# A selective scan's prefix state as a weighted sum, its scan over the own tokens only

**Trace summary.** The page is one execution under the profiler, slowest core; times in us unless marked ns, Lnnn a source line. Parts: engine busy times, 40 slices in busy tenths (PEclk is TensorE's granted clock), DMA queues, the critical chain, the costliest instruction groups (busy, mean ns, idle before and its releaser), DMA issues. The chain is left out here.

```text
span 621.2 us, 6637 instructions; the slowest of 8 cores (614.3 to 621.2 us)
## 1 busy us (share of the span) xinstructions
PE 482.2 (78%) x1934; PEld 302.2 (49%) x1934; DVE 505.4 (81%) x1129; ACT 344.5 (55%) x566; POOL 407.5 (66%) x179
## 2 busy tenths in 40 slices
PE   2599699999799797999599896887768999450026
PEld 0377477775556454555455563344334445340015
DVE  4696753432899698899899999999988987499997
ACT  2322322225889899789989788888654421230003
POOL 0645523300999797798799897999999990097000
PEclk9999799999799798999799998999889999675559
DMA  7997613201423332137426675366114530000001
GB/s 209 336 333 187 222 42 101 69 0 52 145 93 86 80 91 68 42 113 236 169 82 223 221 238 194 134 198 192 45 45 140 169 104 1 0 2 1 1 1 69
DMA packets 25384, 73.50 MB, mean 118 GB/s; under 512 B 4019, under 2 KB 4659, under 8 KB 24260
## 3 DMA queue, kind: packets, MB, share of 16 engines
q1 hardware_dynamic: 25348, 73.07, 37.0%
HBM read 71.98 MB, written 1.08 MB: 118 GB/s over the span
## 5 line engine op out<-in xcount | busy, mean ns | idle before, releaser
L953 POOL TENSOR_TENSOR vy<-u_sb,bbc 128x1024 f32<-128x1024 f32 x128 | 301.3, 2387 | 63.9 <-DVE u_sb L1079 37.3
L1089 DVE TENSOR_TENSOR_SCAN hring<-bank_pair,vy 128x512 f32<-128x512 f32 x256 | 292.8, 1205 | 21.4 <-POOL vy L953 8.9
L794 ACT ACTIVATE bank_pair<-dt_sb,alog 128x512 f32<-128x512 f32 x256 | 176.3, 689 | 57.9 <-DVE hring L1089 56.1
L512 PE MATMUL bank<-tmp,idn 128*128 128x512 f32 x220 | 112.6, 637 | 2.9 <-DVE zth L1106 2.2
L498 PE MATMUL bank<-idn,hring 128*128 128x128 f32 x512 | 73.5, 290 | 43.5 <-DVE hring L1089 43.4
L403 PE MATMUL bank<-hT_part,w_parts 128*128 128x512 f32 x384 | 99.7, 416 | 4.2 <-POOL hT_part L912 3.7
L498 PEld LDWEIGHTS bank<-idn,hring 128*128 128x128 f32 x512 | 60.9, 148 | 79.9 <-DVE hring L1089 73.2
L403 PEld LDWEIGHTS bank<-hT_part,w_parts 128*128 128x128 f32 x384 | 73.6, 194 | 27.6 <-issue 6.1
L770 ACT ACTIVATE tmp<-bank,ccm 128x512 f32<-128x512 f32 x110 | 74.2, 675 | 3.6 <-PE bank L498 3.6
L905 POOL TENSOR_TENSOR w_parts<-wring,w_parts 128x1024 fp32r<-128x1024 f32 x16 | 38.5, 2415 | 56.5 <-DVE w_parts L1024 36.6
L581 PE MATMUL bank<-wring,z_sb 128*128 128x512 f32 x128 | 59.0, 609 | 1.6 <-DMA wring<-in_w_out 1.6
(11 more groups left out here) (156 smaller groups left out, 530.9 us busy)
## 6 DMA issues: line engine op xcount, KB each, us to landing
wring<-in_w_in SPq DMA_DIRECT2D x32, 512.0 KB, 4.7
wring<-in_w_mod SPq DMA_DIRECT2D x32, 512.0 KB, 6.1
bbc<-b_rows SPq DMA_DIRECT2D x63, 256.0 KB, 3.6
dt_sb<-in_w_mod_cols SPq DMA_DIRECT2D x8, 1024.0 KB, 14.1
wring<-in_w_out SPq DMA_DIRECT2D x16, 512.0 KB, 4.3
vy<-in_x SPq DMA_DIRECT2D x4, 512.0 KB, 8.5
u_sb<-in_x SPq DMA_DIRECT2D x1, 1024.0 KB, 11.9
z_sb<-in_x_proj SPq DMA_DIRECT2D x1, 768.0 KB
```

The lines of the kernel that those rows point to most:

```text
L512: pe.matmul(ps[2 + tt][:], idn[:], weighed(step, tt), start=(n == 0), stop=(n == N - 1 or step == PE_SUMS - 1)).then_inc(s["acc_done"], 1)
L794: act.activation(ps[6 + i % 2][:], dt_sb[:, kt, :], ACT.Exp, scale=alog[:, kt, n:n + 1]).then_inc(s["da_ready"], 1)
L953: pool.tensor_tensor(vy[:, i % VR:i % VR + 2], u_sb[:, kt % UR:kt % UR + 2], b, ALU.mult).then_inc(s["v_ready"], 1)
L1089: dve.tensor_tensor_scan(hring[:, i % HR], ps[6 + i % 2][:], vslot(i), 0.0, ALU.mult, ALU.add).then_inc(s["scan_done"], 1)
```

**Starting point.**

| what | value |
|---|---|
| median of 3 runs | 626.97 us (622.49 to 628.6) |
| profiled execution, span of the slowest core | 621.2 us |
| VectorE busy | 505.4 us (81%) |
| TensorE busy | 482.2 us (78%) |
| GpSimd busy | 407.5 us (66%), of this 301.3 us in line 953, 128 instructions |
| ScalarE busy | 344.5 us (55%), of this 176.3 us in line 794, 256 decays |

**Computes.**

```python
def step(h, inp):
    x_t, dt_t, B_t, C_t = inp
    dA = jnp.exp(dt_t[..., None] * A)
    dBx = dt_t[..., None] * B_t[:, None, :] * x_t[..., None]
    h = dA * h + dBx
    y = jnp.einsum('bdn,bn->bd', h, C_t)
    return (h, y)
...
dt = jax.nn.softplus(dt + dt_bias[None, :, None])
A = -jnp.exp(A_log)
```

**Patch.** The state at the end of the prefix is computed as a weighted sum: the product at token t counts with exp(A · sum of the time steps later than t). These sums come from a scan over the time steps in reversed order, once for each of the 16 channel tiles; they are written over the prefix half of `xc_sb`, which is no longer needed once u is made. One ScalarE instruction per tile still makes 512 exponentials: of the sums for the prefix, of the time steps for the own tokens. `tensor_tensor_reduce` on VectorE then multiplies 256 of them by 256 products and sums them into a column of `hend`, which is the initial value of a scan over the 256 own tokens. The ring of states has 12 slots of 256 columns in place of 8 of 512. The rates are held between two bounds instead of one, and `W_branch` has a buffer of its own.

```diff
-HR, VR, UR, BR, WR = 8, 6, 8, 4, 5
+HR, VR, UR, BR, WR = 12, 6, 8, 4, 5
+ER = 4
...
-        hring = sb("hring", [P, HR, T])
+        hring = sb("hring", [P, HR, TM])
+        wbr = sb("wbr", [P, C // P, C])
+        sb("spare", [P, 2 * TM])
...
-        xc_sb = sb("xc_sb", [P, KD, T])
-        dt_sb = sb("dt_sb", [P, KD, T])
+        xd_sb = sb("xd_sb", [P, 2, KD, T])
+        xc_sb, dt_sb = xd_sb[:, 0], xd_sb[:, 1]
...
+        def time_steps_of(kt):
+
+            halves_of_all = xd_sb[:].rearrange("p a k (h t) -> p (a k h) t", h=2)
+            return halves_of_all[:, 2 * kt:2 * kt + 2 * KD + 2:2 * KD + 1]
...
-                    sp.wait_ge(s["u_done"], KD // 2)
-                    sp.dma_start(wbr, W_branch).then_inc(s["ffn_in"], 16)
+                    sp.dma_start(wbr[:], W_branch).then_inc(s["ffn_in"], 16)
...
-                                          hring[:, (GK * step + j) % HR, M0 + tt * P:M0 + (tt + 1) * P], idn[:])
+                                          hring[:, (GK * step + j) % HR, tt * P:(tt + 1) * P], idn[:])
...
-                act.wait_ge(s["u_done"], (kt + tiles) // 2)
+                act.wait_ge(s["later_ready"], kt + tiles)
...
-                act.activation(ps[6 + i % 2][:], dt_sb[:, kt, :], ACT.Exp, scale=alog[:, kt, n:n + 1]).then_inc(s["da_ready"], 1)
+                act.activation(ps[6 + i % 2][:].rearrange("p (h t) -> p h t", h=2), time_steps_of(kt), ACT.Exp, scale=alog[:, kt, n:n + 1]).then_inc(s["da_ready"], 1)
...
-            own.mark(ts(alog[:], alog[:], A_LEAST, -1.0, ALU.max, ALU.mult))
+            own.link(ts(alog[:], alog[:], A_LEAST, A_MOST, ALU.max, ALU.min))
+            own.mark(ts(alog[:], alog[:], -1.0, None, ALU.mult))
...
                 dve.tensor_tensor(u_sb[:, kt % UR:kt % UR + 2], dt_sb[:, kt:kt + 2], xc_sb[:, kt:kt + 2], ALU.mult).then_inc(s["u_done"], 1)
-
-            def scan(i):
-                step = i // GK
+                dve.wait_ge(s["u_done"], kt // 2 + 1)
+                dve.memset(xc_sb[:, kt:kt + 2, M0 - 1:M0], 0.0)
+                for i in range(kt, kt + 2):
+                    dve.tensor_tensor_scan(xc_sb[:, i, M0 - 2::-1], one[:].to_broadcast([P, M0 - 1]), dt_sb[:, i, M0 - 1:0:-1], 0.0,
+                                           ALU.mult, ALU.add).then_inc(s["later_ready"], 1)
+
+            def end_state(i):
+
                 if i % 2 == 0:
                     dve.wait_ge(s["v_ready"], i // 2 + 1)
                 dve.wait_ge(s["da_ready"], i + 1)
+                decays = ps[6 + i % 2][:, 0:M0]
+                dve.tensor_tensor_reduce(decays, decays, vslot(i)[:, 0:M0], 1.0, 0.0, ALU.mult, ALU.add,
+                                         accum_out=hend[:, i % ER:i % ER + 1]).then_inc(s["end_ready"], 1)
+
+            def scan(i):
+                step = i // GK
+                end_state(i)
                 if i >= HR:

                     dve.wait_ge(s["h_turned"], MT * ((i - HR) // GK + 1))
-                dve.tensor_tensor_scan(hring[:, i % HR], ps[6 + i % 2][:], vslot(i), 0.0, ALU.mult, ALU.add).then_inc(s["scan_done"], 1)
+                dve.wait_ge(s["end_ready"], i + 1)
+                dve.tensor_tensor_scan(hring[:, i % HR], ps[6 + i % 2][:, M0:T], vslot(i)[:, M0:T], hend[:, i % ER:i % ER + 1],
+                                       ALU.mult, ALU.add).then_inc(s["scan_done"], 1)
```

More of the change, by code:

```diff
@@ L33 @@
 G_MIN = 0.25
-A_LEAST = 1e-24
+A_LEAST, A_MOST = 1e-24, 3e38
 RESET = 1e28
@@ L190, in build @@
         gcol = sb("gcol", [P, 4])
+        hend = sb("hend", [P, ER])
+        one = sb("one", [P, 1])
         ps = [ctx.enter_context(nc.psum_tensor(f"bank{i}", [P, T], F32)) for i in range(6)]
@@ L200, in build @@
             b_st c_turned c_done dt_mm dt_done u_done dt_ready b_in0 b_in1 b_in2 b_in3 da_ready v_ready
-            scan_done h_turned sum_done z_mm z_ev mod_mm mod_ev z_silu y_turned gate_read gate_done out_mm
+            scan_done end_ready later_ready h_turned sum_done z_mm z_ev mod_mm mod_ev z_silu y_turned gate_read gate_done out_mm
             xres_in ga_ready gb_ready var2_ready rstd2_ready h2_done ssq2_done h2_turned h2_ev logit_mm logit_ev ask answer
@@ L218, in build @@
         ssq = tmp[0:E + 1, 4]
-        wbr = xc_sb[:, 12:14, 0:C]
         def vslot(i):
             return vy[:, i % VR]
+        def time_steps_of(kt):
+            halves_of_all = xd_sb[:].rearrange("p a k (h t) -> p (a k h) t", h=2)
+            return halves_of_all[:, 2 * kt:2 * kt + 2 * KD + 2:2 * KD + 1]
         def ysum(tt):
@@ L255, in build @@
         preT = dt_sb[:, 12].rearrange("p (q c) -> p q c", q=MT)
-        sq_out = hring[:, 0:2].rearrange("p a t -> p (a t)")
-        yp = hring[:, 2:6].rearrange("p (q a) t -> p q (a t)", q=MT)
+        sq_out = hring[:, 0:4].rearrange("p a t -> p (a t)")
+        yp = hring[:, 4:12].rearrange("p (q a) t -> p q (a t)", q=MT)
         gated = [t.rearrange("p (i a) t -> p i (a t)", i=S) for t in (vy[:, 0:8], xc_sb[:, 0:8])]
@@ L983, in _ @@
             dve.memset(nrm[E:E + 1, :], 1.0)
+            own.mark(dve.memset(one[:], 1.0))
             own.mark(dve.memset(corner[:], 0.0))
```

**Forecast.** The loop over 256 tiles was taken as bound by VectorE and GpSimd, nearly level. With the tile unchanged at 1.13 us: 11.4 us added, 4 hidden, plus 4 for a dearer weighted sum, about 11 us: 638 us, range 625 to 656.

**Outcome.** Change in run time: +5.1%.

The kernel became slower: the median went from 624.7 to 657.7 us (four runs each, 650.8 to 662.0 after), a ratio of 1.051 with an interval of 1.042 to 1.061, so 26 to 38 us, in the middle 32. The profiled execution took 650.8 us and its slowest core spans 649.0 us, against a span of 621.2 us before: 27.8 us of the loss lie in this pair of traces. The other three executions after had cores at a granted clock of 0.85 to 0.88, where the profiled one had 0.90 to 0.91 and the profiled one before 0.90 to 0.92 on all cores, so the pair of traces compares like with like.

A forecast was written before the change was run, and what follows sets the result against it.

The forecast's parts named there:

- weighted sum: New VectorE operation over 256 columns in each tile, put at 0.42 us, like a plain 256-column operation that reads a bank.
- half scan: VectorE's scan in each tile, cut from 512 to 256 columns: 0.60 us in sequence, taken as mostly proportional to columns.
- accumulator read: Separate read on VectorE after the operation with an accumulator, in each tile: 83 ns, entered as 0.08 us.
- hand-over: Passing the summed value to the scan that needs it, in each tile on VectorE: 0.03 us added.
- reversed scans: 16 added VectorE scans of 255 columns, about 0.65 us each, 10.4 us in all.
- an error of 0.04 us per tile is 10 us: Caution on the 1.13 us tile sum on VectorE: 0.04 us off per tile makes 10 us over 256 tiles.
- a dearer one: Allowance of 4 us for a weighted sum on VectorE somewhat dearer than the plain operation.
- start of the loop: Four scans and two memsets on VectorE come before the loop and delay its first decay: 3 us.
- a third of the added VectorE time would be hidden: VectorE's waits ahead of scans and its room in the GpSimd-bound stretch hide perhaps a third: 4 of 11.4 us.
- little could be gained before another engine bounds the loop: In the loop, even a much cheaper VectorE gains little before GpSimd, at 1.18 us per tile, bounds everything.
- the other side: Faster case: weighted sum 0.30, scan 0.56, tile 0.97 us; GpSimd then bounds the loop, 615 us; chance of faster 0.11.

**Why the prediction was wrong.**

The prediction had the direction and missed the size: about 11 us more were forecast, 638 us with 656 as the upper bound, and 32 us more came, 658 us (28 us between the two traces).

- The main cause of the loss is the longer tile on VectorE, and in it the wait between the weighted sum and the scan of the same tile. The prediction's sum was 0.60 (half scan) + 0.42 (weighted sum) + 0.08 (accumulator read) + 0.03 (hand-over) = 1.13 us, equal to the old scan. Measured in sequence: 0.67 + 0.32 + 0.14 + 0.10 = 1.23 us. The step that failed is the price of handing the value over: read and hand-over were put at 0.11 us and took 0.24. The read was priced by another operation's read of 83 ns, and the 0.03 us stood in no row. When each scan started from the end state of the tile before, so that every instruction stayed and only this wait was gone, the read lay beside the scan, a tile took 0.99 us and the kernel fell from 1.051 to 1.005 times the time before. With the wait kept and the value unused, a tile still took 1.17 us. With the reversed scans left out and the tile as it was, 1.029 was left: 18 of the 32 us come from the tile alone.
- The 0.03 us of the hand-over fits a single wait and misses what a second one brings. The gap was 0.03 to 0.04 us in the first twelve tiles of the changed kernel and at least 0.10 us in the other 244, the ones where the scan also waits for TensorE to have turned the state in its ring slot. That wait was in the kernel before too, where scans still began every 1.12 us; the change put the weighted sum ahead of it. That it makes the difference of 0.07 us is read from this coincidence, which every kernel that kept both waits shows alike (with the reversed scans left out, with the value unused, with GpSimd's first products held back); no run moved it.
- The prediction's sentence that an error of 0.04 us per tile is 10 us was right, and the error was 0.10 us: 256 tiles make 26 us of VectorE time.
- The half scan was taken as proportional to its columns, 0.60 us. That is what it took with the constant 0 as initial value; with the column it took 0.67. The weighted sum was cheaper than thought, 0.32 against 0.42 (and against the 4 us that the prediction added for a dearer one). These two errors (0.07 too little, 0.10 too much) nearly cancel, so the total goes wrong through the read (0.06 too little) and the hand-over (0.07 too little).
- The reversed scans, which make the sums of later time steps, were put at 16 x 0.65 = 10.4 us. Eleven took about 0.67 us, but five took 2.7 to 2.8 us, because a GpSimd product that reads SBUF was under way, and the group's busy time was 20.5 us. The start of the loop was delayed by 4.8 us instead of 3. Leaving them out gave back 14 us with the wait in place and 10 us without it. The clue stood in the profile before: the multiplication that makes u, also with both inputs in SBUF, took 1930 ns on average against 1.23 us for the first, which ran while GpSimd was idle. When GpSimd's first product was held back until the reversed scans were done, those at the head of the loop took 0.67 us. The Trainium skill, "SBUF — State Buffer", section "Who interferes with whom", states that a VectorE instruction with two SBUF inputs contends with a GpSimd instruction that reads SBUF, and that the shared port pair is an exclusive lock; this trace agrees, 2.77 against 0.66 us.
- That a third of the added VectorE time would be hidden held roughly. Added were about 28 us in the tiles (1.23 against 1.12 us from one start to the next, over 256 tiles) and 20.5 us in the reversed scans, less 5.6 us by which the products u got shorter (15.2 to 9.6 us): 43 us, of which 28 show in the spans of the two traces.
- That little could be gained before another engine bounds the loop held as well: with the weighted sum left out altogether VectorE needed 0.60 us per tile, GpSimd was busy 60.00 of 60 us in one stretch, and the kernel still took 615 us. That this is the time that the prediction gave for the other side is luck. It gave it for a tile of 0.97 us, and with a tile of 0.99 us and the reversed scans in place the kernel took 626 us.

**What to carry to other kernels.**

Splitting one instruction into a pair on the same engine, where the second waits for what the first leaves in an accumulator, must be priced as a chain: here the wait cost 0.24 us per pair beyond the bodies (the read alone 0.14, the gap 0.10), a fifth of the tile, and halving a 1.2 us scan did not pay for it.

Look also at what else stands between the two. In the twelve tiles without a second wait there the gap was 0.03 to 0.04 us. Waiting for the ring slot ahead of the weighted sum instead of behind it would, if the gap falls to that in the other 244 tiles, take an estimated 244 x 0.07 = 17 us off VectorE; this was not tried.

Where the value can come from an earlier instruction with other work between, the read and the gap lie beside that work. Here the two PSUM banks stand against it: the decays of the next tile can be written only once the scan before this one has freed their bank, so a weighted sum drawn ahead of this scan would wait for ScalarE. That reordering was not tried either.

Ahead of adding work to a near-bound engine, look at what the next engine allows: with the weighted sum left out altogether only about 9 us were won here.

**What the runs showed of the hardware.**

- An accumulator read took 142 ns behind `tensor_tensor_reduce` and 83 ns behind the `scalar_tensor_tensor` of line 1010 of the kernel before. Where the scan did not wait for it, it carried the same start time as the scan that follows it.
- A wait of VectorE on its own preceding read cost 0.24 us (1.23 against 0.99 us per tile), and less, about 0.17 us (1.16 against 0.99), in the twelve tiles where no second wait stands ahead of the scan. The Trainium skill, "VectorE: DVE Perf Modes", section "The DRAIN you can't avoid", measures eight copies as equally long with a semaphore after each as with one at the end; for this pair of an accumulator read and a scan the runs here show otherwise. It adds there that the flush between instructions does not make a statistic safe to read in the next one without a semaphore; no run here tried to leave that wait out for the value itself.
- A scan of 256 columns occupied VectorE for 0.60 us with a constant initial value and 0.67 us with a column, 690 and 750 ns long in the records.
- The lock works both ways: a GpSimd product that began while a product u with both inputs in SBUF was under way in the changed kernel took 3.19 us instead of 2.36:

```profile
298.22 2.36 POOL L960 TENSOR_TENSOR vy<-u_sb,bbc 128x1024 f32<-128x1024 f32 x1
...
300.53 1.20 DVE L1088 TENSOR_TENSOR u_sb<-xd_sb 128x1024 f32<-128x1024 f32 x1
...
300.76 3.19 POOL L960 TENSOR_TENSOR vy<-u_sb,bbc 128x1024 f32<-128x1024 f32 x1 [0.18 <-DVE hring L1111]
```
